# Summing a group of edges with three matmuls per tile, on all 128 PSUM rows, in place of five

## The edit

The 192 columns of products are laid out anew: 96 scalars, then the three components of mid3, then 64 columns of mid2. The first matmul takes 128 weight columns (scalars and the first component of mid3), the second the 64 of mid2 as before, and the third 64 (the second and third components of mid3), into the lower half of block 1. The lower halves of blocks 2 and 3 stay zero. The running sums, what VectorE adds, and the tail's copies go from 96 rows to 128. The tail's output weights are laid out to match: one matmul of all 161 columns, one of the 96 vector columns and two of 32 per tile of nodes, accumulating in one bank, in place of one of 65 and three of 32. Layer 3's tail changes likewise, for twice the columns. The weights are zeroed and placed once per layer.

```diff
-            PW, PV = MID, MID + SC
+            PV, PW = MID, P + 2 * VC
...
-                                sums = [(win[0:MID, 0:W], 0, MID, slice(0, 1)), (win[0:SC, W:(1 + XYZ) * W], PW, SC, slice(1, 1 + XYZ))]
-                                for c in range(XYZ):
-                                    sums.append((win[SC:MID, (1 + c) * W:(2 + c) * W], PV + c * VC, VC, slice(0, 1)))
+                                sums = [(win[:, 0:W], 0, P, slice(0, 1)), (win[0:SC, W:(1 + XYZ) * W], PW, SC, slice(1, 1 + XYZ)),
+                                        (win[SC:P, W:2 * W], P, 2 * VC, slice(0, 1))]
...
+                        nc.vector.memset(win_ps[SC:P, 2 * EDGE_WIN:(1 + XYZ) * EDGE_WIN], 0.0).then_inc(w_zeroed, 1)
...
-                                add_window(dve, i - 2, win_ps, MID, 4, EDGE_WIN, summed, added)
+                                add_window(dve, i - 2, win_ps, P, 4, EDGE_WIN, summed, added)
...
-                nc.scalar.activation(self.sums[:, :, :], sums4[0:MID, :, ds(t * P, P)], ACT.Copy).then_inc(self.gathered, 1)
+                nc.scalar.activation(self.sums[:, :, :], sums4[:, :, ds(t * P, P)], ACT.Copy).then_inc(self.gathered, 1)
...
-            def post_sums(self, pe, t, n_first, scalars, vectors):
+            def post_sums(self, pe, t, n_first):
 
                 at_least(pe, self.gathered, t + 1)
-                nc.tensor.matmul(self.post[:, 0:n_first], self.sums[:, 0, :], scalars)
-                for c in range(XYZ):
-                    ins = nc.tensor.matmul(self.post[:, n_first + c:n_first + VF:XYZ], self.sums[:, 1 + c, :], vectors)
+                vec = self.post[:, n_first:n_first + VF]
+                nc.tensor.matmul(self.post[:, 0:n_first + VF], self.sums[:, 0, :], self.w0[:, :], start=True, stop=False)
+                nc.tensor.matmul(vec, self.sums[:, 1, :], self.w1[:, :], start=False, stop=False)
+                for c in range(1, XYZ):
+                    ins = nc.tensor.matmul(vec[:, c:VF:XYZ], self.sums[0:SC, 1 + c, :], self.top[0:SC, :], start=False, stop=c == 2)
                 ins.then_inc(self.posted, 1)
```

More of the change, by code:

```diff
@@ L884, in _ @@
                         pe.wait_ge(w_loaded, W_LOAD)
+                        pe.wait_ge(w_zeroed, len(blocks) + 1)
                         def step(i, s, r):
@@ L982, in products @@
                             at_least(dve, weighed, i + 1)
-                            nc.vector.tensor_tensor(q[:, :, PW:PV], w[:, :, SV:VS], rows[:, :, 0:SC], ALU.mult).then_inc(made, 1)
+                            nc.vector.tensor_tensor(q[:, :, PW:PW + SC], w[:, :, SV:VS], rows[:, :, 0:SC], ALU.mult).then_inc(made, 1)
                             at_least(dve, scaled, i + 1)
@@ L1009, in __init__ @@
                 self.added, self.post, self.node = added, post_bank, node_bank
-                self.zeros = sbuf(ctx, f"{tag}_tail_zeros", [MID, 1])
-                self.w = sbuf(ctx, f"{tag}_tail_w", [P, 512])
+                self.zeros = sbuf(ctx, f"{tag}_tail_zeros", [P, 1])
+                self.w0 = sbuf(ctx, f"{tag}_tail_w0", [P, self.OUTS_N * FEAT + self.EXTRA])
+                self.w1 = sbuf(ctx, f"{tag}_tail_w1", [P, self.OUTS_N * VF])
+                self.top = sbuf(ctx, f"{tag}_tail_top", [P, self.OUTS_N * VC])
+                self.w_zeroed = sem(ctx, f"{tag}_tail_w_zeroed")
                 self.w_loaded = sem(ctx, f"{tag}_tail_w_loaded")
@@ L1014, in __init__ @@
                 self.prep = sem(ctx, f"{tag}_tail_prep")
-                self.sums = sbuf(ctx, f"{tag}_tail_sums", [MID, 4, P])
+                self.sums = sbuf(ctx, f"{tag}_tail_sums", [P, 4, P])
                 self.gathered = sem(ctx, f"{tag}_tail_gathered")
@@ L1025, in gather, with vectors, place_bottom @@
                 at_least(act, self.posted, t)
-                nc.scalar.activation(self.sums[:, :, :], sums4[0:MID, :, ds(t * P, P)], ACT.Copy).then_inc(self.gathered, 1)
+                nc.scalar.activation(self.sums[:, :, :], sums4[:, :, ds(t * P, P)], ACT.Copy).then_inc(self.gathered, 1)
             def clear(self, act, t):
                 gate(act, self.settled, (self.gathered, t + 1))
-                nc.scalar.activation(sums4[0:MID, :, ds(t * P, P)], self.zeros[:, 0:1].unsqueeze(2).to_broadcast([MID, 4, P]),
+                nc.scalar.activation(sums4[:, :, ds(t * P, P)], self.zeros[:, 0:1].unsqueeze(2).to_broadcast([P, 4, P]),
                                      ACT.Copy).then_inc(self.cleared, 1)
-            def post_sums(self, pe, t, n_first, scalars, vectors):
-                at_least(pe, self.gathered, t + 1)
-                nc.tensor.matmul(self.post[:, 0:n_first], self.sums[:, 0, :], scalars)
-                for c in range(XYZ):
-                    ins = nc.tensor.matmul(self.post[:, n_first + c:n_first + VF:XYZ], self.sums[:, 1 + c, :], vectors)
+            def vectors(self, ap, c):
+                return ap.rearrange("p (n u c) -> p n u c", c=XYZ, u=VC)[:, :, :, c]
+            def place_bottom(self, dve, at, source):
+                nc.vector.tensor_copy(self.vectors(self.w1[0:SC, :], 0), source[0:SC]).then_inc(self.w_ready, 1)
+                nc.vector.tensor_copy(self.vectors(self.w1[SC:MID, :], 1), source[SC:MID]).then_inc(self.w_ready, 1)
+                nc.vector.tensor_copy(self.vectors(self.w1[MID:P, :], 2), source[MID:P]).then_inc(self.w_ready, 1)
+                nc.vector.tensor_copy(at, source[MID:P]).then_inc(self.w_ready, 1)
+            def post_sums(self, pe, t, n_first):
+                at_least(pe, self.gathered, t + 1)
+                vec = self.post[:, n_first:n_first + VF]
[3 more added lines that the diff above has]
+                    ins = nc.tensor.matmul(vec[:, c:VF:XYZ], self.sums[0:SC, 1 + c, :], self.top[0:SC, :], start=False, stop=c == 2)
                 ins.then_inc(self.posted, 1)
@@ L1048, in build @@
         class NodeTail(Tail):
+            OUTS_N, EXTRA = 1, 1
             def make(self, ctx, tag):
@@ L1061, in make @@
                 self.rows = sbuf(ctx, f"{tag}_tail_rows", [P, 2, FEAT])
-                self.w_zeroed = sem(ctx, f"{tag}_tail_w_zeroed")
                 self.rooted = sem(ctx, f"{tag}_tail_rooted")
@@ L1074, in load_maps @@
                     sp.dma_start(self.w_s[:, n * SC:(n + 1) * SC], A[w]).then_inc(self.w_loaded, 16)
-                sp.wait_ge(self.w_zeroed, 1)
                 for n, w in enumerate(vector_maps):
@@ L1079, in load_maps, with load_last, zero_maps, place_last @@
                         sp.dma_start(self.w_v[c:VF:XYZ, at:at + VC], A[w]).then_inc(self.w_loaded, 16)
+            def load_last(self, sp, first, scalars, vectors):
+                sp.wait_ge(self.w_zeroed, 3)
+                sp.dma_start(self.w0[0:MID, 0:1], A[first]).then_inc(self.w_loaded, 16)
+                sp.dma_start(self.w0[0:MID, 1:1 + SC], A[scalars]).then_inc(self.w_loaded, 16)
+                sp.dma_start(self.top[0:MID, :], A[vectors]).then_inc(self.w_loaded, 16)
+                sp.dma_start(self.top[MID:P, :], A[vectors][SC:MID, :]).then_inc(self.w_loaded, 16)
+            def zero_maps(self, dve):
+                nc.vector.memset(self.w_v[:, :], 0.0).then_inc(self.w_zeroed, 1)
+                nc.vector.memset(self.w0[:, :], 0.0).then_inc(self.w_zeroed, 1)
+                nc.vector.memset(self.w1[:, :], 0.0).then_inc(self.w_zeroed, 1)
+            def place_last(self, dve):
+                nc.vector.tensor_scalar(self.w0[0:MID, 0:1 + SC], self.w0[0:MID, 0:1 + SC], row_scale[0:MID, 0:1], None, ALU.mult).then_inc(self.w_ready, 1)
+                dve.wait_ge(self.w_zeroed, 3)
+                self.place_bottom(dve, self.vectors(self.w0[MID:P, 1 + SC:1 + FEAT], 0), self.top[:, :].unsqueeze(1))
             def turn(self, pe, t, n_ready):
@@ L1109, in sp_load @@
             def sp_load(self, sp):
-                sp.dma_start(self.w[0:MID, 1:1 + SC], A["L0_gnn_Wl2_s"]).then_inc(self.w_loaded, 16)
-                sp.dma_start(self.w[0:MID, 0:1], A["L0_gnn_Wa"]).then_inc(self.w_loaded, 16)
-                sp.dma_start(self.w[0:MID, 128:128 + VC], A["L0_gnn_Wl2_v"]).then_inc(self.w_loaded, 16)
+                self.load_last(sp, "L0_gnn_Wa", "L0_gnn_Wl2_s", "L0_gnn_Wl2_v")
                 self.load_maps(sp, ["L1_gnn_W1_s", "L1_gnn_W_sc_s"], ["L1_gnn_W1_v", "L1_gnn_W_sc_v"])
@@ L1116, in dve_prep @@
                 k = (SC ** -0.5) * (32.0 ** -0.5) * (MID ** -0.5)
-                nc.vector.memset(self.w_v[:, :], 0.0).then_inc(self.w_zeroed, 1)
+                self.zero_maps(dve)
                 nc.vector.memset(self.zeros[:, :], 0.0).then_inc(self.prep, 1)
@@ L1122, in dve_prep @@
                 nc.vector.tensor_tensor(self.coef[:, :], self.coef[:, :], self.coef[:, :], ALU.mult).then_inc(self.prep, 1)
-                dve.wait_ge(self.w_loaded, 16 * 11)
-                nc.vector.tensor_scalar(self.w[0:MID, 0:1 + SC], self.w[0:MID, 0:1 + SC], row_scale[0:MID, 0:1], None, ALU.mult).then_inc(self.w_ready, 1)
+                dve.wait_ge(self.w_loaded, 16 * 12)
```

(49 more changed lines are left out.)

## What the kernel has to compute

```python
gs, gv = f_s[edge_src], f_v[edge_src]          # gathered rows of the node table
mid0 = w0 * gs * y0                            # 64 scalars
mid1 = w3 * einsum('euc,ec->eu', gv, y1)       # 32 scalars
mid2 = (w1 * gs)[:, :, None] * y1[:, None, :]  # 64 vectors
mid3 = w2[:, :, None] * gv * y0[:, None, None] # 32 vectors
ns0, ns1, nv2, nv3 = (segment_sum(m, edge_dst) for m in (mid0, mid1, mid2, mid3))
out_s = concatenate([ns0, ns1], 1) @ Wl2_s     # 96 rows of weights
out_v = einsum('nuc,uw->nwc', concatenate([nv2, nv3], 1), Wl2_v)
```

## Baseline

| what | us |
|---|---|
| measured, median of 3 (lowest to highest) | 6968.78 (6956.75 to 6973.53) |
| the profiled execution | 6998.4 |
| its span in the profile | 6996.5 |
| TensorE matmul busy | 6395.4 (91%) |
| TensorE weight load busy (overlaps) | 5122.4 (73%) |
| VectorE busy | 4797.7 (69%) |
| ScalarE busy | 3125.6 (45%) |
| GpSimd busy | 4589.4 (66%) |

### Profiler output for the unedited kernel

The page is one execution under the profiler, slowest core; times in us unless marked ns, Lnnn a source line. Parts: engine busy times, 40 slices in busy tenths (PEclk is TensorE's granted clock), DMA queues, the critical chain, the costliest instruction groups (busy, mean ns, idle before and its releaser), DMA issues. The chain is left out here.

```text
span 6996.5 us, 183998 instructions
## 1 busy us (share of the span) xinstructions
PE 6395.4 (91%) x53213; PEld 5122.4 (73%) x53213; DVE 4797.7 (69%) x14528; ACT 3125.6 (45%) x8806; POOL 4589.4 (66%) x4226
## 2 busy tenths in 40 slices
PE   6999999899999969999999999999946879999999
PEld 3777777677777747778878778788736744788887
DVE  4566666567667647777776777777756975666666
ACT  2344444334344436665665666666530012333333
POOL 1777777577777758887787787887810011777776
PEclk9899999889888869897897898988768955999999
DMA  1232322222222224444444444444426701232222
GB/s 60 60 71 69 70 70 68 56 66 69 68 67 68 69 62 82 81 84 79 80 84 79 80 84 79 84 81 82 79 50 167 206 15 33 67 72 70 69 69 60
DMA packets 725317, 526.69 MB, mean 75 GB/s; under 512 B 239146, under 2 KB 672282, under 8 KB 724546
## 3 DMA queue, kind: packets, MB, share of 16 engines
q0 software_dynamic: 263424, 321.38, 22.9%
q1 hardware_dynamic: 461762, 203.68, 11.4%
HBM read 429.10 MB, written 95.52 MB: 75 GB/s over the span
## 5 line engine op out<-in xcount | busy, mean ns | idle before, releaser
L877 POOL DMA_INDIRECT l_edge_g<-node_table,l_edge_idx x2352 | 2351.2, 1000 | 1105.7 <-issue 705.1
L921 PE MATMUL l_edge_win_ps<-l_edge_hot,l_edge_prod 128*32 128x40 f32 (+2 forms) x23520 | 1775.4, 237 | 91.2 <-DVE sums_T L751 90.1
L921 PEld LDWEIGHTS l_edge_win_ps<-l_edge_hot,l_edge_prod 128*32 128x32 f32 (+2 forms) x23520 | 1629.0, 136 | 303.7 <-issue 249.2
L1801 POOL DMA_INDIRECT att_g<-node_table,att_ends x784 | 1245.9, 1589 | 238.8 <-issue 238.2
L946 ACT ACTIVATE l_edge_gy<-l_edge_g,y 128x160 f32<-128x160 f32 x2352 | 811.9, 416 | 880.0 <-DMA l_edge_g<-node_table,l_edge_idx 798.6
L1794 POOL DMA_INDIRECT att_g<-node_table,att_ends x784 | 791.5, 1010 | 308.0 <-issue 279.6
L935 ACT ACTIVATE l_edge_h<-l_edge_h_ps 128x256 f32<-128x256 f32 (+1 forms) x784 | 335.1, 427 | 1115.5 <-PE l_edge_h_ps L897 1105.7
L1821 PE MATMUL att_turn<-ident,sums_T 128*128 128x128 f32 (+1 forms) x4704 | 778.9, 310 | 29.5 <-ACT sums_T L1906 23.1
L1906 ACT ACTIVATE sums_T<-att_turn 128x512 f32<-128x512 f32 (+1 forms) x1176 | 665.5, 591 | 222.7 <-PE att_turn L1821 215.9
L904 PEld LDWEIGHTS l_edge_w_ps<-l_edge_wo,l_edge_h 64*128 64x128 f32 (+1 forms) x4704 | 516.3, 196 | 295.3 <-issue 253.1
L1821 PEld LDWEIGHTS att_turn<-ident,sums_T 128*128 128x128 f32 (+1 forms) x4704 | 575.9, 154 | 205.4 <-issue 121.1
(11 more groups left out here) (259 smaller groups left out, 11337.0 us busy)
## 6 DMA issues: line engine op xcount, KB each, us to landing
l_messages<-att_rows SPq DMA_DIRECT2D x196, 320.0 KB
sum_msg<-l_messages SPq DMA_DIRECT2D x196, 320.0 KB, 3.6
l_edge_g<-node_table,l_edge_idx POOLq DMA_INDIRECT x2352
att_g<-node_table,att_ends POOLq DMA_INDIRECT x1568
att_ea<-in_edge_attr_T SPq DMA_DIRECT2D x196, 64.0 KB
l_scores<-att_score SPq DMA_DIRECT2D x784, 2.0 KB
node_table<-l_tail_rows SPq DMA_DIRECT2D x147, 80.0 KB
l_edge_idx<-in_src_groups SPq DMA_DIRECT2D x588, 2.0 KB
```

Source lines behind the costliest of these rows:

```text
L877: pool.indirect_dma_start(g[s][:, t, :], None, rows_of, bass.IndirectOffsetOnAxis(idx[s][:, t:t + 1], 0)).then_inc(fetched[s], 16)
L921: ins = nc.tensor.matmul(at, q[:, t, lo:lo + width], to[:, t, kinds, :], start=t == 0, stop=t == TG - 1)
L1801: pool.indirect_dma_start(g[s1][:, t, :], None, table[3], bass.IndirectOffsetOnAxis(ends[s1][:, TG + t:TG + t + 1], 0), compute_op=ALU.add ...
```

## A guess before measuring

GpSimd was taken to set the pace nearly throughout the edge stages, leaving a faster TensorE a ceiling of about 95 us (47, 29 and 18). A third of it, 30 us, was taken, giving 6940 us, range 6875 to 7025.

## On the chip

New time over old: 1.0679, so slower.

The kernel became slower: 7456.71 us (median of 9 runs, 7410.46 to 7477.44) against 6984.89 us of before over the runs beside it. The ratio is 1.0679, with a 95% interval of 1.0653 to 1.0705. The profiled execution has a span of 7479.5 us, 483 more than before, and a mean granted clock of 0.753 in place of 0.875.

The account below looks back on a forecast made before the run.

Parts of the forecast that it names:

- GpSimd sets the pace, and a faster TensorE can return 95 us at most: Three edge stages: GpSimd nearly sets the pace; a faster TensorE can return 47, 29 and 18 us, about 95 in all.
- TensorE's time is mostly off the path: Edge stages: the 0.3 us per group saved, 176 us of TensorE time, would mostly not shorten the kernel.
- The change takes 0.4 us per group off the sums, the tail puts 0.1 back: TensorE's sums: 0.98 and 1.27 us per group become 1.15 and 0.7, saving 0.4; wider tail products return perhaps 0.1.
- Strongest other side: an emptier TensorE is granted the low clock more often, 7040 us: First and last stages: low clock costs 0.19 us per group, about 75 us over 392 groups; slower overall had chance 0.23.

## Looking back

### Why the prediction was wrong

The prediction was 6940 us, in 6875 to 7025, with a chance of 0.23 for slower. Measured were 7456.71 us, 6.8% slower than before.

**The main cause is TensorE's granted clock.** It has two levels in these traces, 2.4 GHz and half of that. With c the mean granted clock as a share of full speed, the time at the low level is 2 x (1 - c) x span: 2 x 0.125 x 6996.5 = 1749 us before and 2 x 0.247 x 7479.5 = 3695 us after. At the full clock a group's sums became shorter (2.89 to 2.70 us); at the low one they take 4.75 us and the whole group 8.5, far over the 5.6 us at which GpSimd's gathers let a group through. The first stage went from 5.62 to 6.94 us per group at a clock of 0.65 in place of 0.96, the second from 5.98 to 7.26 at 0.53 in place of 0.85. By the end of the second stage 472.8 of the 483 us by which the profiled span grew were lost; the last stage, at a clock of 0.90 in place of 1.00, lost 9. What shows that the clock is cause and not companion: a useless matmul of 320 columns per group, 0.76 us of added TensorE work with everything else as after the change, made the kernel 253 us faster (7204.07), and returned the first stage to a clock of 0.95 and 5.60 us per group, its low time from 717 to 113 us. Streaming 120 in place of 40 columns under the third matmul's weights, also only added work, gave 369 us back (7087.71).

**"GpSimd sets the pace, and a faster TensorE can return 95 us at most."** Right in the first stage as long as the clock is high: no run beat 5.60 us per group there. In the last stage of before it is doubtful, since TensorE was recorded busy for 900.00 of 900 us at a clock of 1.00; no run tested the 95 us. What followed from it, that TensorE's time is mostly off the path, failed: at the low clock TensorE needs 8.5 us per group and becomes the limit.

**"The change takes 0.4 us per group off the sums, the tail puts 0.1 back."** The direction of the first was right, the size half: 0.2 us at the full clock. The tail (the products with the output weights), the 128-row copies and the new layout together, tried with the sums cut into five matmuls again, cost 0.5% (7025.52 us, 1.0034 to 1.0072). The other 6.3 points come with the split into three. That holds for the whole; the second stage of that run still read a clock of 0.74 and took 6.53 us per group, so part of the loss there comes without the split.

**"Strongest other side: an emptier TensorE is granted the low clock more often, 7040 us."** This is the step that failed, by its size and its weight. The sum behind the 6940 us put the clock's cost at nothing. Only this rival priced it, at 0.19 us per group in the first and last stages, 75 us in all, and the prediction does not say what that price is worked out from. The direction was right. Measured were a clock of 0.65 and 0.53 in the first and second stages and about 1.3 us per group in each (6.94 - 5.62 and 7.26 - 5.98), while the last stage, which the rival counted in, lost 9 us. Nor did the clock fall more often: in the first stage it fell 7 times before and 7 times after, but stayed low for 717 us in all in place of 99, in one spell for 188 us with TensorE recorded busy throughout. The price of a full stay at the low clock was in the trace of before: 116 matmul records in 20 us at 0.50 (290 to 310 us), where 200 us at the full clock held 2026 (400 to 600 us), 203 per 20 us.

That TensorE's idling starts a low spell agrees with the rows, but is not shown: after the change TensorE was busy for 8.58 of the 10 us in which its longest low spell began, but before the change also for 8.85 of 10 us (510 to 520 us) with the clock at 1.00 then and after. The Trainium skill, "TensorE: Matmul & The Clock Gate", Part 1, says that the default state is throttled and that activity releases the throttle. The traces agree that added work brings less low time (717 us in the first stage after the change, 113 with the useless matmul added), but not that a TensorE that the records call busy is thereby released (180.00 of 180 us busy at 0.50).

What stays open is what in the load decides how soon the clock returns. Streaming 80 columns in place of 40 in the third matmul left the clock of the first stage at 0.66, and cutting that matmul into two of 32 weight columns, with 40 columns each, brought 0.91, though both stream as many columns in all. So neither columns nor busy time alone explains it, and no run varied the weight loads by themselves.

### What to carry to other kernels

Before making TensorE's work leaner in a stage where another engine sets the pace, read the granted clock of that stage beside its busy time, and price a full stay at the low clock, not the present mix. Look at how long the low spells last, and not only at how many there are. Where the shape of the matmuls is changed, compare the granted clock of both traces first: here a tidier split with 18% fewer matmul records (43805 for 53213) cost 6.8%, and added work that nobody reads more than paid for itself. A kernel with such a clock can be tested cheaply by adding a useless matmul: if it gets faster and its granted clock rises, the clock was what held it. If it does not, nothing is settled, since here 80 columns in place of 40 in one matmul brought nothing and 120 brought 369 us.

### What the runs showed of the hardware that was not expected

- At the low level TensorE can be recorded busy for 180.00 of 180 us and stay there; before the change the same stage left the low level after some 20 us, at 20.00 of 20.
- In the first stage the number of low spells was the same before and after the change, 7; their length went from at most 23.9 us to between 58.0 and 187.7.
- The effect of added columns came in no even steps: 40, 80 and 120 columns in the third matmul gave a clock in the first stage of 0.65, 0.66 and 0.91.
- The two stages answer differently to the same added matmul: 0.65 to 0.95 in the first, and 0.53 to 0.65 in the second, whose tail has more steps.
